# A fused attention-and-FFN layer on eight cores: first normed chunk applied alone, a shorter statistics chain, filler matmuls in the first wait, and the last input piece loaded as two

### Which function is being tuned?

```python
def _layernorm(x, axis=-1, eps=1e-5):
    m = jnp.mean(x, axis=axis, keepdims=True)
    v = jnp.var(x, axis=axis, keepdims=True)
    return (x - m) / jnp.sqrt(v + eps)
...
k = _l2norm(jnp.einsum('btc,dc->btd', x, Wk).reshape(b, t, H, Dh))
v = jnp.einsum('btc,dc->btd', x, Wv).reshape(b, t, H, Dh)
S_seq = scan(S = g * S + k_t * v_t)      # over time
out = (gate * S_seq * q).reshape(b, t, c)
y = jnp.einsum('btc,dc->btd', out, Wo)
return (y - mu) * lax.rsqrt(var + LN_EPS) * ln_w + ln_b
...
hidden = fwht(silu(x @ W1.T) * (x @ W3.T)); out = hidden @ W2.T
...
x = x + attn(_layernorm(x))
x = x + ffn(_layernorm(x))
```

### Which lines change?

- The last of the four first input pieces is loaded as two halves, each with its own semaphore (`xa3`, `xa4`), so that chunks 12 and 13 are seen before 14 and 15.
- In `rows`, ScalarE squares the mean straight from the accumulator (`asm`), ahead of its copy of the mean; VectorE's multiply (mean by mean) is gone. This holds for all eight LayerNorm blocks.
- Of the first block, chunks 0 and 1 are applied one by one (128x512 each) rather than as a pair; the other seven pairs are as before.
- TensorE issues 24 matmuls of an all-ones matrix into bank 5, which nobody reads, after the first statistics.
- `first` counts in chunks. Head 0 starts on chunk 0 alone; the k group of head 1 starts with pair 1, its v group with pair 2, and head 2 with pairs 3 and 4 (`FIRST_JOIN`). Before, heads 0 and 1 started with pair 0.

```diff
--- before.py
+++ after.py
@@ -25,10 +25,10 @@
 LNX_STRIDE = 1028
 
 SEMS = """
-con coh xa0 xa1 xa2 xa3 xb0 xb1 xb2 xb3 xm0 xm1
+con coh xa0 xa1 xa2 xa3 xa4 xb0 xb1 xb2 xb3 xm0 xm1
 w0 w1 w2 w3 w4 w5 e0 e1 e2 e3 e4 e5 e6 e7
 vconst vsq asq vxh vxs vqh vqs pst
-amu vms vvar aln ars vnm vap vhalo
+amu asm vf vvar aln ars vnm vap vhalo
 dk dv dpn dsq dvc dln drn dkv df2 dscan dcar
 atap cv csilu
 mk mv mq mg mnk mnq msqk mvc mlnk mrnk msqq mlnq mrnq mg1 mg2 mg3 alnb
@@ -95,6 +95,14 @@
     BF_AT[20 + _n] = [("b", 2, _n)]
 BF_AT.update({24 + n: [("a", 12 + n)] for n in range(3)})
 BF_LIST = [b for k in range(NPAIR) for b in BF_AT.get(k, ())]
+
+
+FIRST_JOIN = {(0, 0): 0, (0, 1): 0, (1, 0): 1, (1, 1): 2, (2, 0): 3, (2, 1): 4}
+WARM = 24
+
+
+def xa(h):
+    return f"xa{h // 4 if h < 14 else 4}"
 
 
 def op_of(f, s):
@@ -409,8 +417,10 @@
 
             E.wait_ge(S["vconst"], 6)
             for h in range(NCH):
-                E.wait_ge(S[f"xa{h // 4}"], 16)
+                E.wait_ge(S[xa(h)], 16)
                 stat(0, h)
+            for n in range(WARM):
+                E.matmul(bank(5), ones1[:, :], sqs(0, 0), start=True, stop=True)
 
             def dbank(i, v):
                 return 2 * (i % 3) + v
@@ -420,24 +430,25 @@
                 E.wait_ge(S["dvc"], i + 1)
                 E.matmul(bank(dbank(i, 1)), ones1[:, :], half(sk, i % 2), start=True, stop=True).then_inc(S["dpn"], 1)
 
-            def first(i, v, p0, p1):
+            def first(i, v, c0, c1):
                 ld = (LV if v else LK)[0, i]
-                if p0 == 0:
+                if c0 == 0:
                     wait_w(E, ld)
-                mm = part(dbank(i, v), wbuf(ld), lambda c: blk(c, 0), 2 * p0, 2 * p1)
-                if p1 == 8:
+                mm = part(dbank(i, v), wbuf(ld), lambda c: blk(c, 0), c0, c1)
+                if c1 == NCH:
                     mm.then_inc(S["dv" if v else "dk"], 1)
 
-            for p in range(8):
+            E.wait_ge(S["vf"], 2)
+            for v in range(2):
+                first(0, v, 0, 1)
+            E.wait_ge(S["vap"], 2)
+            for v in range(2):
+                first(0, v, 1, 2)
+            for p in range(1, 8):
                 E.wait_ge(S["vap"], 2 * (p + 1))
-                for i in range(2):
-                    for v in range(2):
-                        first(i, v, p, p + 1)
-                for v in range(2):
-                    if p == 3 + v:
-                        first(2, v, 0, p + 1)
-                    elif p > 3 + v:
-                        first(2, v, p, p + 1)
+                for (i, v), p0 in FIRST_JOIN.items():
+                    if p >= p0:
+                        first(i, v, 0 if p == p0 else 2 * p, 2 * p + 2)
             for hh in range(NCH):
                 E.wait_ge(S[f"xb{hh // 4}"], 16)
                 stat(1, hh)
@@ -848,11 +859,10 @@
 
             nap = 0
 
-            def rows(L, mu, rs, nm, m, q):
+            def rows(L, mu, rs, nm, q):
+                E.wait_ge(S["asm"], L + 1)
+                E.tensor_tensor(nm, bank(q), nm, ALU.subtract).then_inc(S["vvar"], 1)
                 E.wait_ge(S["amu"], L + 1)
-                E.tensor_tensor(nm, mu, bank(m), ALU.mult).then_inc(S["vms"], 1)
-                E.wait_ge(S["vms"], L + 1)
-                E.tensor_tensor(nm, bank(q), nm, ALU.subtract).then_inc(S["vvar"], 1)
                 E.wait_ge(S["ars"], L + 1)
                 E.scalar_tensor_tensor(nm, mu, -1.0, rs, ALU.mult, ALU.mult).then_inc(S["vnm"], 1)
                 E.wait_ge(S["vnm"], L + 1)
@@ -873,13 +883,20 @@
                 E.wait_ge(S["pst"], NCH * (b + 1) if b < 2 else 2 * NCH + 4 * (b - 1))
                 if b:
                     E.wait_ge(S["vap"], 16 * b)
-                rows(b, rd[:, :], half(ra, 0), half(ra, 1), 6, 7)
+                rows(b, rd[:, :], half(ra, 0), half(ra, 1), 7)
 
             for h in range(0, NCH, 2):
-                E.wait_ge(S[f"xa{h // 4}"], 16)
+                E.wait_ge(S[xa(h)], 16)
                 E.tensor_tensor(sqs(0, h), blk(h, 0), blk(h, 0), ALU.mult).then_inc(S["vsq"], 1)
             ln1_rows(0)
-            for p in range(8):
+            E.tensor_tensor(half(rc, 0), blk(0, 0), half(ra, 0), ALU.mult).then_inc(S["vf"], 1)
+            E.wait_ge(S["vf"], 1)
+            E.tensor_tensor(blk(0, 0), half(rc, 0), half(ra, 1), ALU.add).then_inc(S["vf"], 1)
+            E.tensor_tensor(half(rc, 1), blk(1, 0), half(ra, 0), ALU.mult).then_inc(S["vap"], 1)
+            E.wait_ge(S["vap"], 1)
+            E.tensor_tensor(blk(1, 0), half(rc, 1), half(ra, 1), ALU.add).then_inc(S["vap"], 1)
+            nap = 2
+            for p in range(1, 8):
                 apply(0, p, half(ra, 0), half(ra, 1))
             E.wait_ge(S["con"], 16)
             E.tensor_scalar_mul(gb2, gb2, -1.0).then_inc(S["vconst"], 1)
@@ -1160,23 +1177,23 @@
             for n in range(YQ):
                 ysums(n)
             E.wait_ge(S["pys"], ystats_upto(15))
-            rows(4, half(sc, 0), half(ra, 0), half(ra, 1), 6, 7)
+            rows(4, half(sc, 0), half(ra, 0), half(ra, 1), 7)
             for p in range(8):
                 y_pair(0, p)
             E.wait_ge(S["pxs"], NCH)
-            rows(5, half(sc, 0), half(rb, 0), half(rb, 1), 6, 7)
+            rows(5, half(sc, 0), half(rb, 0), half(rb, 1), 7)
             E.wait_ge(S["yx"], NCH)
             for p in range(8):
                 apply(4, p, half(rb, 0), half(rb, 1))
             E.wait_ge(S["pys"], ystats_upto(31))
-            rows(6, half(sc, 0), half(ra, 0), half(ra, 1), 4, 5)
+            rows(6, half(sc, 0), half(ra, 0), half(ra, 1), 5)
             for p in range(8):
                 y_pair(1, p)
                 for f in MULT_PAIR.get(p, ()):
                     mult(op_of(f, 0))
             E.wait_ge(S["pxs"], 2 * NCH)
             E.wait_ge(S["vap"], nap)
-            rows(7, half(sc, 0), half(rb, 0), half(rb, 1), 4, 5)
+            rows(7, half(sc, 0), half(rb, 0), half(rb, 1), 5)
             mult(op_of(6, 0))
             E.wait_ge(S["yx"], 2 * NCH)
             for p in range(8):
@@ -1350,6 +1367,7 @@
             E.wait_ge(S["vconst"], 6)
 
             def rows(L, mu, rs, nm, m):
+                E.square(nm, bank(m)).then_inc(S["asm"], 1)
                 E.copy(mu, bank(m)).then_inc(S["amu"], 1)
                 E.wait_ge(S["vvar"], L + 1)
                 E.activation(rs, nm, AF.Ln, bias=epsc, scale=1.0).then_inc(S["aln"], 1)
@@ -1729,8 +1747,11 @@
             pair_evacuate(NPAIR - 1)
 
         def gpsimd(E):
-            for q in range(4):
+            for q in range(3):
                 E.dma_start(out=att[:, q * 2048:(q + 1) * 2048], in_=d_xdup[0, q]).then_inc(S[f"xa{q}"], 16)
+            for q in range(2):
+                E.dma_start(out=att[:, (6 + q) * 1024:(7 + q) * 1024],
+                            in_=d_xdup[0, 3][:, q * 1024:(q + 1) * 1024]).then_inc(S[f"xa{3 + q}"], 16)
 
             def load(ld):
                 if ld.prev is not None:
@@ -1751,7 +1772,7 @@
                 load(ld)
 
         def sync(E):
-            E.wait_ge(S["xa3"], 16)
+            E.wait_ge(S["xa4"], 16)
             E.dma_start(out=cst_sb[:, :], in_=d_cst).then_inc(S["con"], 16)
             E.dma_start(out=h128_sb[:, :], in_=d_h128).then_inc(S["coh"], 16)
             wait_w(E, LV[0, 5])
```

### Where does the old version spend its time?

How to read it: one execution, slowest core, us unless ns; L and a number is a source line. 1 busy time by engine, 2 the same in 40 slices (tenths; PEclk the granted TensorE clock), 3 DMA queues, 4 the chain that set the end, 5 groups by cost and what they waited for, 6 DMA issues and landing times.

```text
span 2137.2 us, 29278 instructions; the slowest of 8 cores (2129.6 to 2137.2 us)
## 1 busy us (share of the span) xinstructions
PE 2089.2 (98%) x9614; PEld 939.8 (44%) x9614; DVE 1447.4 (68%) x2291; ACT 697.5 (33%) x1106; POOL 180.4 (8%) x344
## 2 busy tenths in 40 slices
PE   6999999999999999999999999999999999999999
PEld 2444444444444444444444444444444444444444
DVE  4768878676666137643888888888888885444442
ACT  2355347735555465421233232232333100000000
POOL 2000000000000100111000000000000000000000
PEclk9999999999999999999999999999999999999999
DMA  9934444344454974788854654445444756555552
GB/s 153 223 67 73 76 73 72 67 69 78 81 89 85 235 125 70 120 137 147 207 109 79 158 93 85 79 85 93 80 80 87 162 108 137 112 110 114 119 118 60
DMA packets 65731, 230.60 MB, mean 108 GB/s; under 512 B 6448, under 2 KB 6576, under 8 KB 64560
## 3 DMA queue, kind: packets, MB, share of 16 engines
q0 software_dynamic: 48960, 178.28, 48.4%
q1 hardware_dynamic: 16624, 50.44, 7.3%
HBM read 385.98 MB, written 20.97 MB: 190 GB/s over the span
## 4 chain that ended last, share of the span: by engine, by line
PE 81%; DVE 8%; DMA 4%; issue 3%; ACT 3%; DVEq 0%; POOL 0%; ACTq 0%; POOLq 0%
PE ps L774 29%; PE ps L379 26%; PE ps L787 18%; PE ps L560 5%; DMA xcv<-wv 1%; DMA xcv<-w 1%; PE ps L725 1%; DMA wring<-w 1%; DVE rc L866 1%; DMA wring<-wv 1%; DVE att L893 1%; ACT xcv L1442 0%; PE ps L421 0%; DVE rc L1256 0%; DVE xcv L869 0%
## 5 line engine op out<-in xcount | busy, mean ns | idle before, releaser
L379 PE MATMUL ps<-xcv,wring 128*128 128x512 bf16 x1152 | 254.0, 379 | 0.8 <-DVE xcv L869 0.6
L379 PE MATMUL ps<-att,wring 128*128 128x512 bf16 x1024 | 228.7, 379 | 0.0
L787 PE MATMUL ps<-x_sb,wring 128*128 128x512 bf16 x960 | 217.3, 379 | 0.0
L774 PE MATMUL ps<-xcv,wring 128*128 128x512 bf16 x864 | 204.1, 379 | 3.2 <-ACT sc L1695 3.2
L1738 POOL DMA_DIRECT2D wring<-w x208 | 110.2, 532 | 1141.0 <-PE ps L774 609.1
L774 PE MATMUL ps<-lnx,wring 128*128 128x512 bf16 x864 | 204.1, 379 | 0.0
L774 PE MATMUL ps<-xcv,lnx 128*128 128x512 bf16 x864 | 204.1, 379 | 0.0
L379 PE MATMUL ps<-lnx,wring 128*128 128x512 bf16 x768 | 172.5, 381 | 0.0
L379 PEld LDWEIGHTS ps<-xcv,wring 128*128 128x128 bf16 x1152 | 111.9, 98 | 136.5 <-issue 2.5
L379 PEld LDWEIGHTS ps<-att,wring 128*128 128x128 bf16 x1024 | 100.1, 98 | 120.7
L1256 DVE TENSOR_TENSOR rc<-wring 128x512 bf16<-128x512 bf16 x60 | 25.5, 425 | 182.8 <-DMA wring<-w 181.6
(11 more groups left out here) (258 smaller groups left out, 2838.3 us busy)
## 6 DMA issues: line engine op xcount, KB each, us to landing
wring<-w POOLq DMA_DIRECT2D x208, 512.0 KB, 5.6
x_sb<-x SPq DMA_DIRECT2D x4, 4096.0 KB, 30.5
wring<-wk POOLq DMA_DIRECT2D x28, 512.0 KB, 6.1
wring<-wv POOLq DMA_DIRECT2D x28, 512.0 KB, 6.2
wring<-wq POOLq DMA_DIRECT2D x16, 512.0 KB, 6.0
wring<-wg POOLq DMA_DIRECT2D x16, 512.0 KB, 7.0
wring<-wo POOLq DMA_DIRECT2D x16, 512.0 KB, 11.1
res<-x_sb SPq DMA_DIRECT2D x8, 1024.0 KB, 31.4
```

The source lines that it names most:

```text
L379: mm = E.matmul(bank(bk), wv[:, c * 128:(c + 1) * 128], rhs(c), start=(c == 0), stop=(c == NCH - 1), skip_group_check=True)
L774: mm = E.matmul(bank(QB[v][out[m]]), lhs[m][:, c * 128:(c + 1) * 128], RHS[m][:, c * SUB:(c + 1) * SUB], start=(n < 4 and c == 0), stop=(c ...
L787: return E.matmul(bank(2 * (d % 2) + s), wbuf(L2[4 * d + u])[:, g * 512 + i * 128: g * 512 + (i + 1) * 128], half(hid_dn(c), s), start=fir ...
```

### What were the times without the change?

| | |
|---|---|
| time, median of two runs | 2176.53 us (2139.2 and 2213.85) |
| the profiled execution's own time | 2138.71 us |
| its span, slowest core (core 6) | 2137.2 us |
| spans of the eight cores | 2129.6 to 2137.2 us |
| TensorE busy | 2089.2 us (98%) |
| VectorE / ScalarE / GpSimd busy | 68% / 33% / 8% |
| granted TensorE clock, mean of each core | 0.996 to 0.998 |

### Faster or slower?

New time over old: 0.9973, so close to no change.

The changed kernel takes 2133.38 us (median of 19 runs) against 2139.35 us (18 runs): ratio 0.9973, interval 0.9965 to 0.9981, so 5.8 us less (4 to 7.5). By a bound of 2% that is the same time.

The account below looks back on a forecast made before the run. TensorE was taken as busy nearly all the time, waiting on a chain where the change acts; 1.8 us at the start plus 0.5 us later made 2.3 us from 2138.7 to 2139.2, expected 2136.7 us, range 2132 to 2176.

Parts of the forecast that it names:

- The later blocks: LayerNorm blocks after the start: the change may give 0.5 us more there.
- The start: Up to TensorE's start at 92.86 us: about 1 us survives, shorter `rows` adds 0.8 us; together 1.8 us.
- The first groups: TensorE's first matmul groups after the first statistics: they end near 51 us, not 53.7.
- the new wait at the norm matmul: ScalarE's copies for heads 0 and 1 last to 55.9 us; TensorE waits for them, leaving about 1 us gain.
- TensorE's first matmul on normed data: After the first statistics and first apply: it should come near 25.7 us instead of 28.6.
- the shorter chain: First statistics: VectorE's multiply is removed, about 0.8 us with its handover.
- the apply of one chunk rather than two: First apply of the first block, half as wide: about 1.2 us removed.
- The split of the last piece: First statistics: only two chunks left when the last input lands, so four matmuls fewer, 0.87 us.
- The fillers: After the first statistics: if they hold the clock, only 0.71 there, most of 1.8 us is kept.
- The danger that the prediction named: At the start: half-clock fillers delay real work, extra DMA issue delays weights 0.5 us; some 3 us lost, 2142 us.

### Why was the prediction right, and where one of its terms was not?

The forecast was a small gain, 2.3 us, nothing near 2%. The kernel became 5.8 us faster (ratio 0.9973, interval 0.9965 to 0.9981). The direction was right, and the time lay in the range, near its lower end; the gain was 2.5 times the sum, mostly through one term.

**The main cause** of the measured outcome is the statistics chain of the eight LayerNorm blocks, one VectorE step shorter. With the old chain put back in all eight and every other edit kept, the kernel took 2139.55 us, ratio 1.0002 (0.9992 to 1.0012): the gain was gone. With the short chain and without the fillers it took 2133.83 us, ratio 0.9975 (0.9964 to 0.9985). The chain from ScalarE's first read of the mean to its logarithm measured 2.27 us before and 1.49 after. But the short chain alone, without the start's edits (split piece, single first chunk, fillers, new order of joining), brought only 2.6 us (seven undisturbed runs, 2136.4 us on average, against 2139.0). So some 3 of the 5.8 us come only when both are there, though the start's edits alone bring nothing; where that part lies stands under what stays open.

**The later blocks: the step that failed.** The prediction allowed 0.5 us for them and named no wait. They gave 3.5 us. The one later wait for a LayerNorm block's own output, the normed activations behind the last attention stage, stayed at 0.6 us. What shrank were four waits that name another releaser: ScalarE's evacuation of a bank near 228 us (1.15 to 0 us) and near 785 us (1.13 to 0.30), and VectorE's multiply ahead of two Hadamard matmuls, near 870 us (0.84 to 0) and 915 us (0.74 to 0), each a mean over the cores. They are waits for an engine that has the LayerNorm chain ahead of the awaited instruction in its own order. With the start's edits kept and the short chain in the first two blocks alone the kernel took 2137.09 us, ratio 0.9989 (0.9980 to 0.9998), and those waits were back to within 0.3 us. With it in the last six alone they shrank as with the whole change, and the two undisturbed runs took 2134.48 and 2135.90 us.

**The start: the size was right, 1.8 us foretold, 2.1 measured, in part by luck** (TensorE's start behind its wait for VectorE, mean 92.6 to 90.5 us). It came in two parts as foretold: 1.4 us by the end of the second statistics (those of sub-block 1), 0.7 us by the second block's chain. With the short chain alone, 1.5 of the 2.1 us were there. On the way to it two errors cancelled. The first groups were foretold to end 2.7 us earlier and ended 1.7 us earlier (53.4 to 51.7, means), and the new wait at the norm matmul was to take 1.7 us back and took 0.3. TensorE's first matmul on normed data came 2.1 us earlier (28.4 to 26.3, means) and not 2.9: the shorter chain gave 0.8 as foretold, the apply of one chunk rather than two 1.05 of 1.2, and the split piece 0.3 of 0.87.

**The split of the last piece: mis-sized.** Foretold 0.87 us. The statistics of the last piece did get shorter by that (18.90 to 20.51 us before, from its first to its last sum of inputs, and 18.61 to 19.36 after, on the profiled cores). But the last input landed later: at 19.03 to 19.15 us in the mean of the cores in the five kernels with the split, at 18.56 to 18.72 us in the three without it. The last sum of inputs started at 19.9 to 20.0 us with the split and at 20.3 to 20.5 without: of 0.87 us, 0.3 to 0.5 stays. Why the halves come later is not shown. GpSimd issues its loads 0.52 us apart, so the last half is issued that much later, about the size of the delay; but it then lies in the queue for some 15 us. The Trainium skill, in DMA: Bandwidth & Descriptors, section Anatomy of one DMA — SWDGE (gpsimd) path, gives a transfer a fixed cost of about 2 us, and says that it is mostly completion latency. No run here shows that cost, only the 0.3 to 0.6 us by which the split input was late.

**The fillers: the clock rose, the time hardly moved.** The prediction expected most of 1.8 us of slow clock back. The loss of clock between 20 and 54 us fell from 5.3 to 1.5 us with them, and yet the whole change without them is as fast to within half a microsecond (0.9975 and 0.9973, intervals overlapping; mean span of the undisturbed executions 2128.3 us without and 2127.7 with them), and alone they gave 1.0000 (0.9990 to 1.0009). First, TensorE was mostly waiting in that stretch, and quicker matmuls only wait longer for VectorE (3.0 instead of 1.9 us). Second, behind the fillers came bursts of 2, 2 and 8 matmuls with waits between them, and the clock fell again on six of eight cores (0.73 in 30 to 40 us on one core, 1.00 on another). The danger that the prediction named, fillers at half clock that delay the real work, did not come: they ran at full clock, 5.34 us for 24, and ended 0.5 us before the first normed data. By the Trainium skill, TensorE: Matmul & The Clock Gate, Part 1: The HAM clock gate, a matmul of 512 columns starts every 426.7 ns at 1.2 GHz and every 215.7 ns at 2.4 GHz. The traces agree: 0.427 us apart at granted clock 0.50 and 0.216 us at 1.00.

**The new wait at the norm matmul: hardly there.** The prediction had TensorE standing for ScalarE's evacuations of the first heads. It did on four of eight cores: the second statistics took 7.3 to 8.05 us there, for 7.12 on the others, some 0.3 us in the mean. The first groups ended too late for more: from TensorE's first matmul on normed data to their end it took 24.8 us on the two cores where the clock held and 25.3 to 26.5 on the six where it fell.

**What stays open.** At a stall of 3.4 us near 373 us, outside all LayerNorm blocks, the clock behind it cost between nothing and 3.4 us, from core to core of one execution. The mean was 1.7 us before, 0.6 with the whole change, 3.0 with the short chain alone (where the stall was 3.77 us) and 2.1 without the fillers. Here is the same stretch on a core of the whole change and on one of the short chain alone (TensorE busy is the second number, clock the third last):

```profile
370.00:380.00 10.00, 6.68 (x31) 3.11 (x32) 5.05 (x7) 9.60 (x15) 0.53 (x1) 1.00 0.21 31
```
```profile
370.00:380.00 10.00, 6.24 (x18) 2.28 (x17) 4.96 (x7) 9.69 (x13) 0.00 (x0) 0.66 0.31 52
```

31 matmuls in one and 18 in the other. In the profiled executions this is most of what parts the short chain alone from the whole change: of 3.2 us of mean span, some 0.6 is the later start, 0.4 the longer stall and 2.3 the clock (rounded, they add up to 3.3). Over all undisturbed executions the two lie 2.6 us apart (2130.3 us over 7, 2127.7 over 15), so the difference is no accident of one execution, but one profile of each kernel can't say how much of it is clock every time. Why the stall is longer with the short chain alone, and why the clock then falls more often, is not shown. Nor is it shown which of the start's edits helps: only the fillers were taken out by themselves, not the split, the single first chunk or the new order of joining.

### What carries over to other kernels?

When a helper is shortened, list every place that calls it, and at each read what the bottleneck engine waits for next, whatever instruction the profile names as releaser: in-order engines pass a delay on to work that has nothing to do with the helper. Try edits together as well as alone: here one set gave nothing alone and doubled the gain of the other. Filler matmuls did not pay here; expect them to only where slow matmuls, not another engine's output, set the end of the stretch, and where the work behind them comes without gaps. Count what a finer load does to its landing before counting what it starts earlier.

### What did the runs show of the hardware?

Loading 1 of 4 input pieces as two halves made the last input land 0.3 to 0.6 us later (19.03 to 19.15 us against 18.56 to 18.72), with the DMA engines full (share 0.98 to 1.05 from 8 to 20 us). The clock fell behind 24 fillers on six of eight cores though no wait of TensorE in the stretch was over 2.1 us. The clock after one and the same 3.4 us stall stayed at 1.00 on some cores and fell on others, down to 0.66 over the 10 us; in time this is as much as the whole effect of some of the edits studied here.
